# First queries and two score chunks placed earlier on TensorE, between two layers of a four-layer graph kernel

**Profiler page.** How to read it: one execution, slowest core, us unless ns; L and a number is a source line. 1 busy time by engine, 2 the same in 40 slices (tenths; PEclk the granted TensorE clock), 3 DMA queues, 4 the chain that set the end, 5 groups by cost and what they waited for, 6 DMA issues and landing times.

```text
span 523.3 us, 9072 instructions
## 1 busy us (share of the span) xinstructions
PE 490.5 (94%) x3158; PEld 448.7 (86%) x3158; DVE 347.5 (66%) x683; ACT 223.9 (43%) x340; POOL 91.2 (17%) x218
## 2 busy tenths in 40 slices
PE   2889999999889999999978999999999999999993
PEld 1779999999778888888866999999999999999991
DVE  2678888798596888888745545566655455666643
ACT  4666767575544243343413334243333333343230
POOL 1212121053211211212210010111111111111112
PEclk9998999999999999999999999999999999999996
DMA  8999999950245342433400222222112222221100
GB/s 292 374 393 378 389 392 398 387 228 1 90 153 171 152 160 86 155 110 132 162 0 1 81 81 91 92 92 83 54 47 87 90 90 90 90 90 56 45 11 22
DMA packets 27311, 77.17 MB, mean 147 GB/s; under 512 B 1937, under 2 KB 18577, under 8 KB 20369
## 3 DMA queue, kind: packets, MB, share of 16 engines
q1 hardware_dynamic: 26432, 75.12, 39.6%
q10 hardware_dynamic: 848, 1.64, 0.9%
HBM read 74.66 MB, written 2.10 MB: 147 GB/s over the span
## 4 chain that ended last, share of the span: by engine, by line
PE 86%; DMA 7%; DVE 3%; ACT 2%; issue 1%; POOL 1%; POOLq 0%; SPq 0%; DVEq 0%
PE psum L1248 19%; PE psum L1405 6%; PE psum L1407 6%; PE psum L1406 6%; PE psum L1311 6%; PE psum L1309 6%; PE psum L1310 6%; PE psum L1393 5%; DMA column_pairs<-adjT_dram 5%; PE psum L1196 3%; PE psum L1200 3%; PE psum L1198 3%; PE psum L1428 3%; PE psum L1189 2%; PE psum L1232 1%; PE psum L1230 1%
## 5 line engine op out<-in xcount | busy, mean ns | idle before, releaser
L1248 PE MATMUL psum<-X,incidences 128*128 128x256 f32 x512 | 118.0, 379 | 0.1
L1248 PEld LDWEIGHTS psum<-X,incidences 128*128 128x128 f32 x512 | 93.9, 190 | 11.5 <-ACT X L631 0.5
L1405 PE MATMUL psum<-opA_hi,part_hi 128*128 128x256 f32 x256 | 75.6, 295 | 0.3 <-DVE ysum L1013 0.3
L722 ACT ACTIVATE part_hi<-psum 128x512 fp32r<-128x512 f32 x64 | 36.6, 597 | 87.7 <-PE psum L1393 87.2
L1407 PE MATMUL psum<-opA_hi,part_lo 128*128 128x256 f32 x256 | 72.4, 283 | 0.0
L1406 PE MATMUL psum<-opA_lo,part_hi 128*128 128x256 f32 x256 | 72.4, 283 | 0.0
L1196 PE MATMUL psum<-opA_hi,keyT_hi 128*128 128x256 f32 x192 | 57.6, 300 | 4.2 <-DVE opA_lo L800 4.2
L1200 PE MATMUL psum<-opA_hi,keyT_lo 128*128 128x256 f32 x192 | 54.9, 286 | 0.0
L1198 PE MATMUL psum<-opA_lo,keyT_hi 128*128 128x256 f32 x192 | 54.8, 286 | 0.0
L1309 PE MATMUL psum<-keyT_hi,q_hi 128*128 128x512 f32 x128 | 54.8, 428 | 0.0
L1311 PE MATMUL psum<-keyT_hi,q_lo 128*128 128x512 f32 x128 | 51.2, 400 | 0.0
(11 more groups left out here) (172 smaller groups left out, 976.2 us busy)
## 6 DMA issues: line engine op xcount, KB each, us to landing
raw<-adjT_dram SPq DMA_DIRECT2D x16, 1024.0 KB, 4.8
raw<-adj_dram SPq DMA_DIRECT2D x16, 1024.0 KB, 4.9
column_pairs<-adjT_dram SPq DMA_DIRECT2D x7, 1536.0 KB, 12.4
X<-adj_dram SPq DMA_DIRECT2D x8, 1024.0 KB, 12.3
incidences<-adj_dram SPq DMA_DIRECT2D x8, 1024.0 KB, 13.0
X<-adjT_dram SPq DMA_DIRECT2D x2, 1024.0 KB, 10.5
X<-x_dram SPq DMA_DIRECT2D x2, 1024.0 KB, 10.4
incidences<-adjT_dram SPq DMA_DIRECT2D x2, 1024.0 KB, 8.1
```

The costliest lines, as they stand in the source:

```text
L1248: last = nc.tensor.matmul(acc_weighted[s], inc[s][:, j * P:(j + 1) * P], X[:, j, :], start=j == 0, stop=j == TILES - 1)
L1405: nc.tensor.matmul(attended, hi, opA_hi[:, j, :], start=j == 0, stop=False)
```

**Timings so far.**

| | before |
|---|---|
| time, median of three runs | 526.15 us |
| time of the profiled execution | 525.1 us |
| its span in the profile | 523.3 us |
| TensorE matmul busy | 490.5 us (94%) |
| VectorE busy | 347.5 us (66%) |
| ScalarE busy | 223.9 us (43%) |
| TensorE on the chain that ended last | 86% |
| mean granted clock of TensorE | 0.985 |

**Task.**

```python
def _L1_gnn_ref(cur, incidence_m):
    head = (incidence_m > 0).astype(incidence_m.dtype)
    head = head / jnp.maximum(jnp.sqrt(jnp.sum(head * head, axis=-1, keepdims=True)), EPS)
    inc = incidence_m + head
    return (inc @ cur) / jnp.sum(inc, axis=-1, keepdims=True)

def _L2_gnn_ref(x, spatial_encoding, edge_encoding, Wq, bq, Wk, bk, Wv, bv):
    q, k, v = x @ Wq.T + bq, x @ Wk.T + bk, x @ Wv.T + bv
    a = q @ k.T * scale + spatial_encoding + edge_encoding
    return jax.nn.softmax(a, axis=-1) @ v

x = _layernorm(x + _L0_gnn_ref(x, adj, L0_gnn_weight), axis=-1)
x = _layernorm(x + _L1_gnn_ref(x, adj), axis=-1)
x = _layernorm(x + _L2_gnn_ref(x, adj, adj, L2_gnn_Wq, ...), axis=-1)
x = _layernorm(x + _L3_gnn_ref(x, adj, ...), axis=-1)
```

**Patch.** On TensorE the first queries move from step 16 to step 14, in front of the second quarter of tile 14's sum; score chunks 0 and 2 of layer 2's tile 0 move from the start of step 17 (behind the transposes of tile 15) to step 16, in front of these transposes. On ScalarE the high parts of the queries move from step 17 to step 15, behind a wait for the last sign pass. On VectorE the low parts move from step 17 to step 16; `full_edges` (six small operations on edge counts) stays in step 17.

```diff
@@ ScalarE
             def step1(t, s):
                 for q in range(CHUNKS):
-                    if q == 1 and isinstance(t, int) and t == TILES + 1:
+                    if q == 3 and isinstance(t, int) and t == TILES - 1:
+                        act.wait_ge(L1["signs"], TILES)
                         for o in range(DC):
                             queries_hi(0, o, q_first[o])
@@ VectorE
-                if isinstance(t, int) and t == TILES + 1:
-                    dve.wait_ge(L2["q_hi"], DC)
+                if isinstance(t, int) and t == TILES:
                     for o in range(DC):
                         queries_lo(0, o, q_first[o])
+                if isinstance(t, int) and t == TILES + 1:
                     full_edges()
@@ TensorE
             def step1(t, s):
-                if isinstance(t, int) and t == TILES + 1:
-
-                    pe.wait_ge(L2["q_lo"], DC)
-                    pe.wait_ge(L1["y"], TILES - 1)
-                    pe.wait_ge(L1["key_lo"], TILES - 4)
-                    scores(0, 0, 0)
-                    scores(0, 0, 2)
                 for q in range(CHUNKS):
                     if q == 1 and isinstance(t, int) and t == TILES:
+                        pe.wait_ge(L2["q_lo"], DC)
+                        pe.wait_ge(L1["y"], TILES - 1)
+                        pe.wait_ge(L1["key_lo"], TILES - 4)
+                        scores(0, 0, 0)
+                        scores(0, 0, 2)
+                    if q == 1 and isinstance(t, int) and t == TILES - 2:
                         pe.wait_ge(L1["key_lo"], 2)
                         pe.wait_ge(F["lo"], 3)
                         for o in range(DC):
```

**After the run.** New time over old: 0.9925, so faster.

The changed kernel takes 520.34 us (median of ten runs, 519.28 to 521.63). Against the kernel before it stands at a ratio of 0.9925, with a 95% interval of 0.9901 to 0.9949: a gain of 0.5 to 1.0%. Before, three runs gave 526.15 us. They are the first of ten, of which two (565.47 and 835.48 us) are slow runs that the ratio leaves out, and the other eight took 520.81 to 526.52 us.

The account below looks back on a forecast made before the run. TensorE was taken to bound the kernel before and after; with transposes at 270.4, a wait to 272.1, values 0.8 and chunks 2.8, the seam ends at about 275.7 against 279.23, gaining 3.5 us: 522.6 us, range 520.8 to 524.8.

Parts of the forecast that it names:

- The idle time ahead of the transposes: Between the layers, TensorE's 3.19 us wait for tile 15's rows goes; rows at about 270.0, transposes at 270.4 without a wait.
- The low query parts: In VectorE's list ahead of tile 15's normalisation: 0.88 us from 268.69, named as delaying it until 270.50.
- The small edge operations: In VectorE's list, named with the low query parts as standing before tile 15's normalisation at 270.50; no size of their own.
- The price of the moved queries: In tile 14: queries of about 1.5 us push tile 15's sum and `ysum` from 265.68 to about 267.2.
- The new wait: Behind tile 15's transposes: its values need its keys and tile 14's `opA_lo`, so TensorE idles about 1.5 us, to 272.1.
- the half clock: Behind the seam's idle time: granted clock averages 0.57 between 272 and 276, losing about 1.7 us more.
- The danger that the prediction named: New idle time halves the clock for some 3 us; gain shrinks to 1.8 us, 524.3 us; within 0.5% given chance 0.35.
- A gain of 3.5 us: At the seam's end: values (0.8) and two remaining chunks (2.8) end at about 275.7, against 279.23 before.

**Why the prediction was right.**

**The main cause.** Between the two layers TensorE lost time in two ways, and the change takes back 3.37 us of it: from the value matmuls of tile 12 to the last score matmul of tile 0, the stretch fell from 27.90 to 24.53 us. Of that, 1.84 us are idle time (3.19 us before, 1.35 after), and 1.53 us are matmuls that ran at half the clock behind the long idle time and now run at the whole one. The kernels in between split it once more, each by the stretch of one profiled execution:

| what was done | stretch, us | less than the line above by, us |
|---|---|---|
| the kernel before | 27.90 | |
| before, with idle TensorE given 12 matmuls without use | 26.36 | 1.54: the clock |
| queries moved, chunks left behind the transposes | 25.27 | 1.09: the last rows are normalised earlier, idle 2.10 in place of 3.19; the clock whole here too |
| queries moved and two chunks in front (the change) | 24.53 | 0.74: the chunks fill the wait, idle 1.35 |

**The idle time ahead of the transposes.** The prediction said that the 3.19 us in which TensorE waited for the rows of tile 15 would go, since the query parts no longer stand in front of their normalisation on VectorE and two score chunks fill the rest. It was right: the transposes start right behind the chunks. Of what held VectorE up it named the smaller part. From the sum of tile 15 (`ysum`) to its normalisation (`xn`) it took 4.82 us before (265.68 to 270.50) and 2.31 after (266.15 to 268.46). The low query parts, which the prediction named, are 0.88 of these 2.51 us; VectorE's wait of 1.70 us for ScalarE's high parts ahead of them, which it left out, is the larger share and went with them. (The small edge operations, which it named too, still stand in front of the normalisation.) Either half of the change alone gives only part: with the queries moved alone TensorE still idled 2.10 us (stretch 25.27 us); with the chunks alone in front (and the queries a little earlier in the same step, since the chunks need them) it waited 1.12 us for the query parts ahead of the chunks (stretch 25.93).

**The price of the moved queries.** Twelve query matmuls were to push tile 15's sum back by 1.5 us. From the first value matmul of tile 12 to that sum it took 14.35 us before (265.68 - 251.33) and 15.78 after (266.15 - 250.37): 1.43 us. The queries weren't saved, they only went to a place where TensorE was not waiting. The 2.51 us won on VectorE less these 1.43 are the 1.08 us by which the last rows come earlier.

**The new wait.** The prediction named a wait of about 1.5 us behind the transposes, since the values of tile 15 need what VectorE writes last there (`opA_lo` of tile 14). It was 1.35 us, on just that operation. This wait is why 3.19 us of idle time gave back only 1.84. (The same wait for `opA_lo` stood there with the chunks alone in front; with the queries moved alone the chunks covered it.)

**The clock.** The prediction put the half clock at 1.7 us, worked out from an average of 0.57 over four microseconds. It measured 1.54 us when the idle time alone was filled, with 12 matmuls that nobody reads. The Trainium skill (TensorE: Matmul & The Clock Gate, the section "HAM oscillation — how this bites in real kernels") says that idle gaps of TensorE bring its clock from 2.4 to 1.2 GHz, and that the loss is half of the time spent there. The traces agree: between these two levels an average of 0.57 over four microseconds makes 3.44 us at the lower one, and half of that is 1.72, near the 1.54 measured; with the gap filled, the granted clock stayed at 1.00 over the same score matmuls. The danger that the prediction named, the clock falling again in the new wait, did not come in the profiled executions: after 1.35 us of idle time, and in the kernels with 2.10 us (queries alone) and with 1.12 and 1.35 us (chunks alone), the clock stayed whole. With the 2.10 us that may be luck of the execution: early in the same one, another 2.10 us of idle time was followed by a clock of 0.53. Whether a wait of 1.35 us can bring the half clock, no run shows.

**The sum and the level.** A gain of 3.5 us was forecast and 3.37 us measured in the stretch; the ratio of the times, 0.9925 (0.9901 to 0.9949), holds the 0.9936 that 3.37 us of 524.1 make. All timed executions together fit this: the granted clock averages 0.9856 over 25 of the kernel before and 0.9895 over ten after. The difference of 0.0039 is, by an estimate, 2.0 us of 520, and with the 1.84 us of idle time it makes about the 3.78 us that lie between the medians (524.12 and 520.34). The level was off: 520.34 us lies 0.46 us under the low end of the range, 520.8. The forecast started from 526.15 us, the median of three runs, and 25 later runs of the same kernel gave 524.12. The term that was mis-sized is that starting point: from 524.12 the same gain of 3.5 us leads to 520.6.

**What stays open.** Each stretch is one profiled execution, and the clock also falls elsewhere in some executions and not in others: in the profile of before it averages 0.83 between 40 and 50 us and in that of after 1.00. Twenty-five later executions of the kernel before were timed: six had a mean clock of 0.987 or more over the whole execution and took 520.8 to 522.3 us; the other nineteen, at 0.986 or less, took 523.6 to 526.4. It may be that in the six the clock did not fall at this place; they were not profiled, so that is not shown.

**What to carry to other kernels.**

Where two stages meet, look in the list of the busiest engine for work that needs nothing from the last link, and place it in front of the wait for that link; then look for the next wait, which decides how much of the first one comes back. Price an idle gap of TensorE by the granted clock behind it as well as by its own length: here the clock was 1.53 us of 3.37. To separate the two, fill the gap with matmuls that nobody reads: here the transposes behind the gap kept their place (19.65 us into the stretch, 19.64 before) and the clock changed. Since the clock does not fall alike in every execution, compare its average over many of them before one profile is believed.

**What was not expected of the hardware.**

Work without use made the kernel faster: twelve matmuls in the gap took the median from 524.12 to 521.52 us (ratio 0.9949, 0.9927 to 0.9971), with no other operation moved.

The length of an idle gap does not settle what the clock does behind it. At the seam, 3.19 us were followed by four microseconds at 0.57, and 2.10 us, with the queries moved alone, by 1.00. Early in the kernel, too, a gap of 2.10 us was followed by 0.53 in one execution, and the same gap in another by 1.00. The first two lines are from the kernel with the queries moved alone, the next two from the kernel after:

```profile
27.62 0.36 PE L1197 MATMUL psum<-opA_hi,keyT_hi 128*128 128x256 f32 x1 [2.10 <-DVE opA_lo L801]
28.00:30.00 2.00, 2.00 (x12) 0.53 0.98 353
```

```profile
28.00 0.35 PE L1197 MATMUL psum<-opA_hi,keyT_hi 128*128 128x256 f32 x1 [2.10 <-DVE opA_lo L801]
28.00:30.00 2.00, 2.00 (x15) 1.00 0.97 366
```

In the kernel before even 1.78 us were followed by 0.57:

```profile
40.17 0.46 PE L1196 MATMUL psum<-opA_hi,keyT_hi 128*128 128x256 f32 x1 [1.78 <-DVE opA_lo L800]
40.00:42.00 2.00, 1.83 (x9) 0.57 1.09 355
```

Near the end of the kernel all five profiles have the same gap of 2.94 us, in code that is the same in all of them. The four microseconds around its end average 0.69 before and 0.94 with the chunks alone in front; here are the change, the queries moved alone, and the matmuls without use:

```profile
508.90:512.90 4.00, 2.17 (x6) 0.82 0.00 0
```

```profile
509.06:513.06 4.00, 2.20 (x6) 0.54 0.00 0
```

```profile
510.60:514.60 4.00, 1.74 (x6) 0.89 0.01 2
```

So a gap that was harmless in one profile is not shown to be harmless. What decides between the executions stays open.
